# A routed vision block on eight cores: contexts in head-by-slot rows, sums taken into products, and ten zero products ahead of the feed-forward

### What is the reference?

```python
h = h + L0_attn(layernorm(h))                      # first attention
hidden = layernorm(h)
normed = _ln(hidden, g1, b1)                       # hidden + routed block
scores = sigmoid(normed @ Wr + br)
idx = top_k(-scores, 6)                            # 6 of 37 tokens by lowest score
q, kk, v = normed @ Wq + bq, normed @ Wk + bk, normed @ Wv + bv   # 12 heads of 16
probs = softmax(q @ kk.T / 4)
attn_out = (probs @ v) @ Wo + bo                   # used for the 6 tokens alone
w = scores / (sum(scores) + 1e-6)
pooled = sum(w * normed)
mix_out = (normed + scores * pooled) @ Wm + bm
hh = hidden + where(in idx, attn_out, mix_out)
out = h + hh + gelu(_ln(hh, g2, b2) @ W1 + bf1) @ W2 + bf2        # W1 192x768
```

### What does the change do?

The product of probabilities and values is turned round, so that contexts have the 108 head-by-slot rows on partitions and 96 channels in columns. VectorE masks them by head. The scatter now takes a selection matrix of the same 108 rows (the slot pattern repeated for the 6 heads), so one product sums over heads and scatters to the token rows at once, with channels on partitions. ScalarE copies that, and the projection follows it, on token rows. The mixed path is added in PSUM by an identity product, and the norm's statistics are read from PSUM. The spread matrix loses its identity, for which the mix has a second product. The bias of the keys, the spread and the copy of the mix columns go to ScalarE, the unrouted mask to GpSimd, and the two steps that laid out queries by head become one step for each half. Eight zero products follow the projection of group 1 and two follow the turning of group 1's norm; they write a bank that nothing reads. The first feed-forward chunk goes ahead of the projection of group 2.

```diff
-                dve.tensor_scalar(sel[0:n, g, 0:SLOTS[g]], cst("slot", n)[:, 0:SLOTS[g]], n_less[0:n, g:g + 1], n_tied[0:n, g:g + 1],
+                s = SLOTS[g]
+                dve.tensor_scalar(sel[0:n, g, 0:HC * s].rearrange("p (h s) -> p h s", h=HC), cst("slot", n)[:, 0:s].unsqueeze(1).broadcast_to([n, HC, s]), n_less[0:n, g:g + 1], n_tied[0:n, g:g + 1],
                                   ALU.subtract, ALU.is_equal).then_inc(sel_ready, 1)
-                dve.tensor_scalar(unrouted[0:n, g:g + 1], n_less[0:n, g:g + 1], n_tied[0:n, g:g + 1], float(SEL),
-                                  ALU.add, ALU.is_ge).then_inc(unrouted_ready, 1)
...
-                dve.scalar_tensor_tensor(out=spread[0:n, g, 0:n], in0=mine[0:n, g, 0:n], scalar=share[0:n, g:g + 1], in1=ident[0:n, 0:n],
-                                         op0=ALU.mult, op1=ALU.add).then_inc(spread_ready, 1)
...
-                dve.tensor_tensor(vm2[0:n, g], bank(VM_BANK, n, 0, 2 * E), bv_none[0:n], ALU.add).then_inc(vm2_copied, 1)
+                dve.tensor_tensor(v2[0:n, g], bank(VM_BANK, n, 0, E), bv[0:n], ALU.add).then_inc(v2_ready, 1)
...
-            def own_ctx2(g):
...
-                dve.tensor_tensor(mine2, y_bank(g, EH, 0, 2 * HC * s).rearrange("p (k h s) -> p k h s", k=2, h=HC),
-                                  cst("head", EH).unsqueeze(1).unsqueeze(3).broadcast_to(wide), ALU.mult).then_inc(own_done, 1)
-                dve.wait_ge(own_done, g + 1)
-                dve.tensor_reduce(ctx2_t[0:EH, g, :, 0:s], mine2.rearrange("p k h s -> p k s h"), AX_X, ALU.add).then_inc(ctx2_ready, 1)
+            def mask_ctx2(g):
...
+                dve.tensor_tensor(ctx2[0:hs, g, :, 0:EH], y_bank(g, hs, 0, 2 * EH).rearrange("p (k e) -> p k e", k=2),
+                                  own.unsqueeze(1).broadcast_to([hs, 2, EH]), ALU.mult).then_inc(ctx2_ready, 1)
...
-            def residual2(g):
...
-                dve.tensor_tensor(h3[0:n, g], y_bank(g, n, SCAT_AT, E), mixed[0:n, g], ALU.add).then_inc(h3_ready, 1)
-                dve.wait_ge(h3_ready, g + 1)
-                dve.bn_stats(stats3[0:n, g], h3[0:n, g]).then_inc(stats3_done, 1)
+            def moments3(g):
+                n = ROWS[g]
+                dve.wait_ge(h3_summed, g + 1)
+                dve.bn_stats(stats3[0:n, g], y_bank(g, n, SCAT_AT, E)).then_inc(stats3_done, 1)
...
+            def keep_mask(g):
...
+                pool.tensor_scalar(unrouted[0:n, g:g + 1], n_less[0:n, g:g + 1], n_tied[0:n, g:g + 1], float(SEL),
+                                   ALU.add, ALU.is_ge).then_inc(unrouted_ready, 1)
...
+            def copy_m2(g):
...
+                act.copy(m2[0:n, g], bank(VM_BANK, n, E, E)).then_inc(m2_ready, 1)
+
+            def bias_k2(g):
...
+                for k in range(2):
+                    act.activation(k2_t[0:EH, g, k, 0:n], y_bank(g, EH, k * n, n), ACT.Identity, bias=bk[:, k:k + 1]).then_inc(k2t_ready, 1)
+
+            def lay_spread(g):
...
+                act.activation(spread[0:n, g, 0:n], mine[0:n, g, 0:n], ACT.Copy, scale=share[0:n, g:g + 1]).then_inc(spread_ready, 1)
+
+            def copy_h3(g):
+                n = ROWS[g]
+                act.wait_ge(stats3_done, g + 1)
+                act.copy(h3[0:n, g], y_bank(g, n, SCAT_AT, E)).then_inc(h3_copied, 1)
...
-            def copy_attn2(g):
-                act.wait_ge(ao_done, g + 1)
-                act.copy(attn2[:, g], x_bank(g, WIDE, AO_AT, E)).then_inc(attn2_copied, 1)
+            def copy_ctx2(g):
+                n = ROWS[g]
+                act.wait_ge(scat_done, g + 1)
+                act.copy(ctx2_t[:, g, :, 0:n], x_bank(g, EH + 1, 0, 2 * n).rearrange("p (k t) -> p k t", k=2)).then_inc(ctx2_copied, 1)
...
             def keep_warm(n):
+                pe.wait_ge(h2_ready, G)
                 zeros(n, pair[IDLE_BANK // 2][:, IDLE_BANK % 2])
...
                 for k in range(2):
-                    mm = pe.matmul(y_bank(g, EH, k * s, s), vm2[0:n, g, half(k)], probs2_t[0:n, g, k * s:(k + 1) * s], start=True, stop=True)
+                    mm = pe.matmul(y_bank(g, s, k * EH, EH), probs2_t[0:n, g, k * s:(k + 1) * s], v2[0:n, g, half(k)], start=True, stop=True)
                 mm.then_inc(pv2_done, 1)
 
+            def scatter(g):
...
+                for k in range(2):
+                    mm = pe.matmul(x_bank(g, EH + 1, k * n, n), ctx2[0:s, g, k], sel_t[0:s, g, 0:n], start=True, stop=True)
+                mm.then_inc(scat_done, 1)
+
+            def mix(g):
...
+                pe.matmul(bank(VM_BANK, n, 0, E), ident[0:n, 0:n], m2[0:n, g], start=True, stop=False)
+                pe.wait_ge(spread_ready, g + 1)
+                pe.matmul(bank(VM_BANK, n, 0, E), spread[:, g, 0:n], m2[:, g], start=False, stop=True).then_inc(mix_done, 1)
+
             def project2(g):
...
+                out = y_bank(g, n, SCAT_AT, E)
+                pe.matmul(out, ident[0:n, 0:n], mixed[0:n, g], start=True, stop=False)
+                pe.wait_ge(ctx2_copied, g + 1)
+                pe.matmul(out, ctx2_t[:, g, 0, 0:n], w_o2[:, 0], start=False, stop=False)
+                pe.matmul(out, ctx2_t[:, g, 1, 0:n], w_o2[:, 1], start=False, stop=True).then_inc(h3_summed, 1)
...
             probs_values2(1)
+            scatter(0)
+            scatter(1)
             project2(0)
-            scatter(0)
+            scores2(2)
             project2(1)
-            scores2(2)
-            scatter(1)
+            keep_warm(8)
             turn_probs2(2)
             mix(2)
             probs_values2(2)
             turn_n3(0)
             turn_n3(1)
+            keep_warm(2)
+            scatter(2)
+            ff1(0, 0)
             project2(2)
-            ff1(0, 0)
-            scatter(2)
             ff1(0, 1)
```

More of the change, by code:

```diff
@@ L50 @@
 RELW = TOKP + TOK - 1
-WIDE = 96
 MIXP = GT + 1
 CONST, _at = {}, 0
-for _name, _n in (("ident", 128), ("flip", GT), ("apart", GT), ("same", GT), ("lower", GT), ("slot", GS), ("headq", HC), ("head", HC)):
+for _name, _n in (("ident", 128), ("flip", GT), ("apart", GT), ("same", GT), ("lower", GT), ("slot", GS), ("headq", HC), ("own", EH), ("own_last", EH)):
     CONST[_name] = (_at, _at + _n)
@@ L58 @@
 CONST_COLS = _at
-ROWNAMES = ("g1", "b1", "Wr", "bv", "none", "g2", "b2", "bf2")
+ROWNAMES = ("g1", "b1", "Wr", "bv", "g2", "b2", "bf2")
 FIRST_ROWS = 3
@@ L86, in vit_block @@
         rows = sb("rows", [MIXP, len(ROWNAMES), E])
-        g1, b1, w_r, _, _, g2, b2, b_ff2 = (rows[0:GT, n] for n in range(len(ROWNAMES)))
-        bv_none = rows[0:GT, 3:5].rearrange("p a e -> p (a e)")
+        g1, b1, w_r, bv, g2, b2, b_ff2 = (rows[0:GT, n] for n in range(len(ROWNAMES)))
         warm = sb("warm", [128, 128])
@@ L147, in vit_block @@
             sb(n, [GT, G]) for n in ("n_less", "n_tied", "total", "total_e", "total_inv", "share"))
-        sel, unrouted = sb("sel", [GT, G, WIDE]), sb("unrouted", [GT, G])
-        sel_t = sb("sel_t", [WIDE, G, GT])
+        sel, unrouted = sb("sel", [GT, G, HS[0]]), sb("unrouted", [GT, G])
+        sel_t = sb("sel_t", [HS[0], G, GT])
         spread = sb("spread", [MIXP, G, GT])
@@ L161, in spent @@
             return flat.rearrange("p (g n) -> p g n", g=shape[0])
-        qk2, vm2 = spent(GT, G, 2 * E), sb("vm2", [MIXP, G, 2 * E])
+        qk2, m2 = spent(GT, G, 2 * E), sb("m2", [MIXP, G, E])
+        v2 = sb("v2", [GT, G, E])
         k2_t = sb("k2_t", [EH + 3, G, 2, GT])
-        q2 = sb("q2", [EH, G, 2, GS])
         q2_heads = sb("q2_heads", [EH + 3, G, 2, HS[0]])
@@ L168, in vit_block @@
         negmax2, den2, den2_inv = (sb(n, [HS[0], G, 2]) for n in ("negmax2", "den2", "den2_inv"))
-        probs2_t, own = spent(GT, G, 2 * HS[0]), spent(EH, G, 2 * HS[0])
-        ctx2_t = sb("ctx2_t", [EH + 1, G, 2, WIDE])
-        attn2 = sb("attn2", [WIDE, G, E])
+        probs2_t = spent(GT, G, 2 * HS[0])
+        ctx2, ctx2_t = sb("ctx2", [HS[0], G, 2, EH + 1]), sb("ctx2_t", [EH + 1, G, 2, GT])
         mix_kept = sb("mix_kept", [GT, G, E])
@@ L195, in vit_block @@
         X_BANK, Y_BANK, VM_BANK = (6, 1, 4), (7, 0, 5), 3
-        ROW_AT, GATHER_AT, SELT_AT, AO_AT = 224, 336, 376, 224
+        ROW_AT, GATHER_AT, SELT_AT = 224, 336, 376
         S2_AT, SCAT_AT = 224, 224
@@ L202, in vit_block @@
         FF2_BANK = (0, 2, 3)
-        IDLE_BANK = 7
+        IDLE_BANK = 2
         WARM_UP = 7
@@ L243, in vit_block @@
                              "total_inv_done", "share_done", "spread_ready"))
-        qk2_done, qk2_copied, vm2_done, vm2_copied, k2_turned, k2t_ready = (
-            sem(n) for n in ("qk2_done", "qk2_copied", "vm2_done", "vm2_copied", "k2_turned", "k2t_ready"))
-        gather_done, selt_copied, q2_ready, q2h_ready = (sem(n) for n in ("gather_done", "selt_copied", "q2_ready", "q2h_ready"))
+        qk2_done, qk2_copied, vm2_done, k2_turned, k2t_ready = (
+            sem(n) for n in ("qk2_done", "qk2_copied", "vm2_done", "k2_turned", "k2t_ready"))
```

(159 more changed lines are left out.)

21 lines of the change are left out of this document (6 added, 15 removed).

### What does the profiler show before the change?

One profiled execution on the slowest core, in us unless ns is written; L12 is line 12 of the kernel. 1 busy time (PEld: TensorE's weight loads), 2 busy tenths in 40 slices (PEclk: granted clock), 3 DMA queues, 4 the chain that ended last, 5 costly groups with the idle time before them and its releaser, 6 DMA issues.

```text
span 101.7 us, 1659 instructions; the slowest of 8 cores (98.3 to 101.7 us)
## 1 busy us (share of the span) xinstructions
PE 83.7 (82%) x539; PEld 73.8 (73%) x539; DVE 61.6 (61%) x183; ACT 40.6 (40%) x130; POOL 38.8 (38%) x63
## 2 busy tenths in 40 slices
PE   5955994699699958689997899599984589999980
PEld 5843983588598947588895888399862459999960
DVE  0002279933896795799878997895987970612110
ACT  0500056129544494976522230173424165533220
POOL 7300152306904908773953910202602981600000
PEclk9999999759999999999999999966999855799998
DMA  2989999202999990000000000000000000001100
GB/s 30 309 176 263 247 230 221 65 0 35 261 220 264 249 251 20 0 3 6 0 0 0 0 0 6 0 0 0 3 0 3 0 0 6 0 0 34 34 0 22
DMA packets 4284, 7.53 MB, mean 74 GB/s; under 512 B 1090, under 2 KB 2590, under 8 KB 4276
## 3 DMA queue, kind: packets, MB, share of 16 engines
q1 hardware_dynamic: 3748, 6.68, 27.3%
q10 hardware_dynamic: 528, 0.75, 3.1%
HBM read 7.20 MB, written 0.23 MB: 73 GB/s over the span
## 4 chain that ended last, share of the span: by engine, by line
PE 42%; DVE 23%; DMA 10%; POOL 8%; issue 7%; ACT 4%; SPq 2%; DVEq 0%; POOLq 0%
DMA w_v<-in_w_v 10%; PE pair L1341 6%; PE pair L1184 4%; POOL w_qk_lo L375 4%; PE pair L1172 3%; DVE w_v_hl L726 3%; DVE logits L764 2%; POOL bias L382 2%; DVE negmax L767 2%; DVE probs_t L779 2%; PE pair L1297 2%; DVE n L923 2%; PE pair L1323 2%; PE pair L1324 2%; PE pair L1282 2%
## 5 line engine op out<-in xcount | busy, mean ns | idle before, releaser
L554 ACT ACTIVATE logits<-logits,negmax 111x111 f32<-111x111 f32 (+1 forms) x24 | 8.7, 368 | 2.7 <-DVE negmax L767 2.7
L1060 PE MATMUL pair<-w_tok,x_t 128*111 128x192 f32 (+1 forms) x36 | 7.2, 349 | 2.6 <-DMA x_t<-in_x_t 2.5
L1184 PE MATMUL pair<-w_o,ctx_t 96*111 96x192 f32 (+1 forms) x48 | 8.7, 328 | 0.1
L1060 PEld LDWEIGHTS pair<-w_tok,x_t 128*111 128x111 f32 (+1 forms) x36 | 5.9, 179 | 3.7 <-DMA x_t<-in_x_t 2.0
L1184 PEld LDWEIGHTS pair<-w_o,ctx_t 96*111 96x111 f32 (+1 forms) x48 | 7.3, 165 | 0.6 <-ACT ctx_t L560 0.4
L390 POOL TENSOR_TENSOR probs<-logits,den_inv 111x444 f32<-111x444 f32 (+1 forms) x6 | 5.1, 844 | 6.8 <-DVE den_inv L772 6.8
L616 ACT ACTIVATE x_t<-pair,vecs 128x222 f32<-128x222 f32 (+1 forms) x12 | 4.6, 385 | 6.7 <-PE pair L1326 6.4
L705 DVE BATCH_NORM_STATS2 stats<-pair 111x6 f32<-111x192 f32 (+1 forms) x3 | 1.1, 361 | 9.6 <-PE pair L1064 9.6
L1341 PE MATMUL pair<-w_ff,x_t 128*111 128x192 f32 (+1 forms) x36 | 6.8, 331 | 0.0
L1172 PE MATMUL pair<-probs_t,v 111*96 111x111 f32 (+1 forms) x48 | 5.6, 258 | 1.3 <-DVE probs_t L779 1.3
L1172 PEld LDWEIGHTS pair<-probs_t,v 111*96 111x96 f32 (+1 forms) x48 | 4.9, 163 | 2.2 <-issue 1.2
(11 more groups left out here) (186 smaller groups left out, 263.6 us busy)
## 6 DMA issues: line engine op xcount, KB each, us to landing
w_qk<-in_w_qk SPq DMA_DIRECT2D x2, 384.0 KB, 8.8
w_tok<-in_w_tok ACTq DMA_DIRECT2D x2, 288.0 KB, 4.6
w_o<-in_w_o SPq DMA_DIRECT2D x1, 576.0 KB, 5.1
w_ff<-in_w_ff SPq DMA_DIRECT2D x1, 576.0 KB, 8.3
rows<-in_rows SPq DMA_DIRECT2D x1, 420.0 KB, 8.3
w_v<-in_w_v SPq DMA_DIRECT2D x2, 192.0 KB, 7.9
w_qk<-in_w_qk SPq DMA_DIRECT2D x2, 192.0 KB, 10.6
w_qk<-in_w_b SPq DMA_DIRECT2D x1, 384.0 KB, 4.8
```

The costliest lines, as they stand in the source:

```text
L554: act.activation(exp1[0:n, u, i * n:(i + 1) * n], logits[0:n, u, i * n:(i + 1) * n], ACT.Exp, bias=negmax[0:n, u, i:i + 1], accum_out=den1 ...
L1060: pe.matmul(out, x_of(g, c), w_tok[:, c], start=(c == 0), stop=False)
L1184: mm = pe.matmul(bank(WO_BANK, n, 0, E), ctx1_t[:, hd, cols(g)], w_o[:, hd], start=(hd == 0), stop=(hd == H1 - 1))
```

### What were the times without the change?

| | |
|---|---|
| median of 3 runs | 102.96 us (102.69 to 103.39) |
| profiled execution: span of the slowest core | 101.7 us |
| spans of the eight cores | 98.3 to 101.7 us |
| mean granted clock, cores 0 to 7 | 0.931, 0.963, 0.929, 0.960, 0.930, 0.932, 0.959, 0.932 |
| PE busy | 83.7 us (82%) |
| DVE (VectorE) busy | 61.6 us (61%) |
| ACT (ScalarE) busy | 40.6 us (40%) |
| POOL (GpSimd) busy | 38.8 us (38%) |
| chain that ended last | PE 42%, DVE 23%, DMA 10%, POOL 8%, ACT 4% |

### What was predicted before the run?

From 72 us the slowest core was taken to alternate between VectorE and TensorE, with the feed-forward TensorE-bound to the end. Sum: 103.0 - 1.3 (chain) + 0.5 (extra products) - 2.5 (clock) = 99.7 us, between 97.6 and 102.3.

### Did it help?

The kernel now needs 2.0% more time.

The changed kernel takes 104.97 us (median of 4 runs, 104.64 to 106.58) against 102.82 us for the kernel before; the ratio is 1.0202 with a 95% interval of 1.0117 to 1.0288. It is slower, by 1.2 to 2.9%. Executions fall into fast and slow ones: a ratio with an interval compares the fast ones alone, and a median takes in all.

The account below looks back on a forecast made before the run.

Parts of the forecast that it names:

- The clock term: TensorE's idle gap from 77 us: eight zero products keep the clock at 2.4 GHz, returning about 2.5 us; 70% likely.
- shortens the chain between values and norm: Group 1's context to third layer norm: less VectorE work brings the feed-forward's start 1.3 us forward.
- the extra products: TensorE, each mix and each projection: an added identity product of about 0.33 us; 0.5 us taken back in all.
- the late copy: Group 2, ahead of its norm: the copy holds the norm up; with half-speed zeros, the slower case of 104.2 us.

### Why was the prediction wrong?

The forecast was 99.7 us, 3% faster, with 97.6 to 102.3 us as range; it came out at 104.97 us, 2% slower. The main cause is that the restructured block, meant to be shorter, is 3.0 us longer at full clock, and 2.16 us of that come from where its steps stand in the fixed lists of ScalarE and GpSimd. The measure is the stretch from the last residual addition behind the first attention (group 2's) to the last output addition. The kernel before with only the zero products added takes 33.36 us for it, and the changed kernel 36.38 us, on cores whose granted clock was 1.00 in all of it; by the medians of the whole kernels it is 101.89 against 104.97 us, 3.1 us.

**The clock term held in direction.** The forecast gave the zero products 2.5 us, with a chance of 70%. With them the clock at 83 us is 1.00 instead of 0.50; the changed kernel without them took 107.56 us, 2.6 us more. In the kernel before, from which the forecast counted, they gave less: 101.89 instead of 102.89 us, ratio 0.9847 (0.9740 to 0.9954). Eight take 1.95 us, where 1.8 us had been estimated, and fit into the idle time. The Trainium skill (TensorE: Matmul & The Clock Gate, What's actually happening) says that activity of the engine releases it from its half rate; here the trace agrees, with 2.74 of 3 us busy ahead of the place where the clock had been 0.50, instead of 0.85.

**The failing step was "shortens the chain between values and norm", a gain of 1.3 us by the start of the feed-forward, less 0.5 us for the extra products.** It was read off from VectorE, which was nearly full before. The chain did not get shorter: from group 1's product of probabilities and values to the statistics of its third layer norm it is 4.40 us before and 4.46 us after, on core 3 at full clock. The relief of VectorE (5.4 us less work in all) did not bring that product forward either. TensorE gathers group 1's slots 2.69 us into the stretch in both kernels, and starts the product 1.54 us later than before. VectorE now waits for TensorE: it sits idle for 2.00 us before group 0's statistics. Group 0's statistics come 14.68 us into the stretch instead of 12.66, and group 1's 15.95 instead of 14.35. The forecast net gain of 0.8 us was a loss of 1.6 us up to there. At the feed-forward's first product it is 1.5 us (21.02 against 19.49 us in the kernel before with the zeros, cores 3 and 5). Three things account for 2.55 of the 3.02 us of the whole stretch:

- 1.46 us: a copy of group 2's contexts in ScalarE's list stands behind the Gelu table load and a copy of its sum behind six Gelu instructions, and its merge stands behind two adds on GpSimd. The table load is 1.28 us here, the value that the Trainium skill has (ScalarE: Activation LUTs, What ACT_TABLE_LOAD costs: about 1283 ns for the load). The drain of about 1380 ns that the section counts to each switch does not show: the next activation starts 0.02 us after the load's end. The copy of the contexts starts 1.33 us after the product that it waits for. With the copies and the merge put earlier, the stretch fell from 36.38 to 34.92 us and the kernel to 103.68 us. How much each of the three gives was not measured. The copy of the sum is new; the other two steps stood at such places before the change too, where TensorE had a feed-forward chunk between the projection and the scatter. The prediction named the late copy, but only among the ways in which it could go wrong.
- 0.70 us: the copy of group 0's mix stands behind the rounding of group 2 in ScalarE's list, where it stood ahead before the change, and TensorE waits 0.97 us for its bank. With this one line moved, the stretch fell to 35.68 us and the kernel to 103.43 us. The prediction did not look at this place.
- 0.39 us: the identity products, found by leaving them out of the kernel with both other edits, at full clock. They cost 0.72 us up to group 1's statistics, but only 0.08 us at the feed-forward's first product (20.33 against 20.25 us), the place for which the forecast took 0.5 us for the extra products. That the 0.39 us at the end are near it is luck.

The remaining 0.47 us was not isolated. Without the identity products group 1's product of probabilities and values still starts 0.40 us later than before the change (10.35 against 9.95 us).

**The early fall of the clock.** In the profiled run of the changed kernel five of eight cores fell to half clock 4.5 to 5.1 us into the stretch, which costs them 1.2 or 2.0 us (37.57 and 38.40 against 36.38 us), and the time is that of the slowest core; before the change two of eight did. Over all profiled runs, 12 of 24 cores fell early in the three kernels that have the 0.97 us wait, and 7 of 40 in the five that don't. The wait begins 4.50 us into the stretch. On core 4 of the changed kernel, where that is at 65.23 us, the clock falls with it, and not after it:

```profile
65.10:65.20 0.10, 0.10 (x2) 0.00 (x0) 0.07 (x1) 0.00 (x0) 0.00 (x0) 1.00 0.00 0
65.20:65.40 0.20, 0.03 (x1) 0.00 (x0) 0.20 (x1) 0.14 (x1) 0.00 (x0) 0.51 0.00 0
...
66.20 0.66 PE L1242 MATMUL pair<-w_qk_hi,w_v_hi 128*111 128x384 f32 x1 [0.97 <-ACT mix_kept L634]
```

(The first two rows are busy time by stretch: length, PE, PEld, VectorE, ScalarE, GpSimd, granted clock, DMA.) So the wait did not bring the fall there, and the falls without it begin at 3.2 to 4.7 us. What goes with the wait is the length: 7 of its 12 falls last 6.8 us and 5 last 3.4 us, while all 7 without it last 3.4 us. What brings the early fall stays open.

With both edits of the lists and all else as in the change, the stretch was 34.22 us on every core, and the kernel was faster than the one before, ratio 0.9847 (0.9790 to 0.9905). So 2.16 of the 3.02 us lay in the order of the lists. The other 0.86 us stays: the kernel before with the zeros alone has the shorter stretch (33.36 us) and, against the kernel before, the same ratio, so no run shows a gain from the restructuring itself. The kernel before was not run with its lists put right in the same way.

### What carries over to other kernels?

Work taken from a busy engine shortens the time only if that engine, and not the one that it takes turns with, ends the waits; and each piece handed to another engine takes a place in a fixed list, behind whatever that list waits for. Here VectorE lost 5.4 us of work, and the chain from values to norm stayed at 4.4 us. Before moving a copy, ask who frees the bank with it and what stands ahead of it (a table load, a run of Gelus, a rounding that waits itself). Price a change to the clock apart from a change to the chain, by running each alone: here the zeros alone took 1.0 us off and the rest of the change put 3.1 us on. When an edit of the lists makes the new kernel faster, give the old one the same edit before the structure gets the credit.

### What was not expected of the hardware?

The kernel with both edits of the lists and without the six identity products, of 0.33 us each, has less work for TensorE, and in its profiled run the clock fell late on five of eight cores, where it did on none with the products. TensorE had been busy for 2.89 of 4 us ahead of the fall, against 3.40 of 4 us in the same place with them. The two cores at full clock were 0.39 us faster, but that run took 105.20 us. Whether leaving work out makes this kernel slower is not shown: the medians are 104.32 and 102.70 us without an interval, and the quickest runs of the two are level, 101.79 and 101.53 us.

The length of the stretch is also very regular: at full clock it repeats within 0.05 us between cores of a kernel, and an early fall adds one of few amounts (1.2 or 2.0 us in the changed kernel), as it lasts 3.4 or 6.8 us.
